# Running softmax sums of attention chunks 4 to 7 on GpSimd instead of VectorE

**Trace summary.** One profiled execution on the slowest core, in us unless ns is written; L12 is line 12 of the kernel. 1 busy time (PEld: TensorE's weight loads), 2 busy tenths in 40 slices (PEclk: granted clock), 3 DMA queues, 4 the chain that ended last, 5 costly groups with the idle time before them and its releaser, 6 DMA issues.

```text
span 1068.4 us, 15882 instructions; the slowest of 8 cores (1060.8 to 1068.4 us)
## 1 busy us (share of the span) xinstructions
PE 1014.2 (95%) x5190; PEld 481.1 (45%) x5190; DVE 483.4 (45%) x890; ACT 411.9 (39%) x671; POOL 49.0 (5%) x70
## 2 busy tenths in 40 slices
PE   3779989999999999999999999999999999999997
PEld 1444435445444544444444444444444444444443
DVE  0052758694876869575442234343122324222222
ACT  1464455664655565555252132231312312221111
POOL 3002000000001000001302010000000000000000
PEclk9999999999999999999999999999999999999999
DMA  9949673826243843438999965231112111210001
GB/s 180 174 99 160 120 158 66 192 59 155 44 106 97 182 110 94 124 100 142 218 187 190 169 110 110 91 87 50 51 59 80 40 40 40 79 40 1 1 30 69
DMA packets 121634, 109.58 MB, mean 103 GB/s; under 512 B 79699, under 2 KB 96084, under 8 KB 121556
## 3 DMA queue, kind: packets, MB, share of 16 engines
q1 hardware_dynamic: 99684, 69.23, 24.7%
q0 software_dynamic: 21872, 39.34, 22.9%
HBM read 97.56 MB, written 25.17 MB: 115 GB/s over the span
## 4 chain that ended last, share of the span: by engine, by line
PE 84%; DVE 6%; DMA 4%; issue 4%; ACT 1%; POOL 0%; DVEq 0%; ACTq 0%; POOLq 0%
PE pb L671 31%; PE pb L683 16%; PE pb L587 10%; PE pb L619 4%; PE pb L555 4%; DMA arena<-xT 4%; PE pb L594 3%; PE pb L575 3%; PE pb L458 2%; DVE st L847 2%; PE pb L470 2%; PE pb L601 2%; PE pb L418 2%; PE pb L614 1%; DVE arena L945 1%
## 5 line engine op out<-in xcount | busy, mean ns | idle before, releaser
L671 PE MATMUL pb<-arena 128*128 128x512 bf16 x1536 | 332.2, 379 | 0.0
L671 PEld LDWEIGHTS pb<-arena 128*128 128x128 bf16 x1536 | 150.3, 98 | 181.0
L1096 DVE SCALAR_TENSOR_TENSOR arena<-pb,arena 128x512 bf16<-128x512 f32 x96 | 65.9, 691 | 222.6 <-PE pb L671 187.2
L683 PE MATMUL pb<-arena 128*128 128x512 bf16 x768 | 166.4, 379 | 0.0
L820 ACT ACTIVATE arena<-pb 128x512 bf16<-128x512 f32 x96 | 56.4, 597 | 216.5 <-PE pb L671 216.4
L587 PE MATMUL pb<-arena 128*128 128x512 bf16 x512 | 122.2, 382 | 5.4 <-DVE arena L854 3.2
L683 PEld LDWEIGHTS pb<-arena 128*128 128x128 bf16 x768 | 75.1, 98 | 90.6
L847 DVE BATCH_NORM_STATS2 st<-arena 128x6 f32<-128x512 f32 x160 | 102.9, 685 | 9.4 <-DVE arena L963 1.9
L763 ACT ACTIVATE arena<-pb 128x512 bf16<-128x512 f32 (+2 forms) x144 | 78.8, 557 | 28.6 <-PE pb L458 21.6
L587 PEld LDWEIGHTS pb<-arena 128*128 128x128 bf16 x512 | 49.9, 98 | 65.7 <-issue 8.4
L1057 DVE TENSOR_TENSOR arena<-arena 128x512 f32<-128x512 f32 (+3 forms) x100 | 65.3, 653 | 25.8 <-ACT arena L763 24.5
(11 more groups left out here) (127 smaller groups left out, 870.0 us busy)
## 6 DMA issues: line engine op xcount, KB each, us to landing
arena<-x SPq DMA_DIRECT2D x7, 2048.0 KB
arena<-wgu POOLq DMA_DIRECT2D x23, 512.0 KB, 16.0
x2d<-arena SPq DMA_DIRECT2D x32, 256.0 KB, 2.6
y<-arena SPq DMA_DIRECT2D x15, 512.0 KB, 2.9
arena<-xT POOLq DMA_DIRECT2D x7, 1024.0 KB, 29.9
arena<-wdT POOLq DMA_DIRECT2D x3, 2048.0 KB, 34.7
od<-arena SPq DMA_DIRECT2D x32, 128.0 KB
arena<-od SPq DMA_DIRECT2D x16, 256.0 KB
```

What stands on the lines that cost most here:

```text
L671: mm = t.matmul(bank[:], wsb[:, ch, :], x3T[q % 2][:, ch, :], start=(ch == 0), stop=(ch == 7))
L683: mm = t.matmul(bank[:], hs[h][:, 128 * j:128 * (j + 1)], wd_blk[h // 8][:, h % 8, 512 * half:512 * (half + 1)], start=(h == 0), stop=(h = ...
L1096: v.scalar_tensor_tensor(hs[h], pb[2 * (h % 4) + 1][:], INV127, hs[h], OP.mult, OP.mult).then_inc(hs_sb, 1)
```

**Starting point.**

| What | Value |
|---|---|
| Time, median of 3 runs | 1073.13 us (1072.54 to 1076.45) |
| Profiled execution's own time | 1069.99 us |
| Its span on the slowest core | 1068.4 us |
| TensorE matmul busy | 1014.2 us, 95% |
| VectorE busy | 483.4 us, 45% |
| ScalarE busy | 411.9 us, 39% |
| GpSimd busy | 49.0 us, 5% |
| Chain that ended last | TensorE 84%, VectorE 6%, DMA 4%, issue 4%, ScalarE 1% |

**Computes.**

```python
# x: (4, 4096, 1024)
x = layernorm(x + softmax_causal((x@Wq) @ (x@Wk).T / sqrt(128)) @ (x@Wv) @ Wo)
x = layernorm(x + x + gated low-rank experts(x))     # 2 of 8 experts, rank 64, gates from one row
x = layernorm(x + retention(x))                      # (Q K^T * 0.99^(t-s)) V, transposed and reshaped
x = layernorm(x + down(silu(gate(x)) * up(x)))       # hidden 3072, int32 weights / 127
```

**Modification.** GpSimd takes over the copy that starts each sum and the adds of chunks 4 to 7; VectorE's loop loses them. The waits and the counts of `acc_sb` stay as they are. GpSimd's program, which was a list of loads, now walks the places too: the loads of `xT` for chunks 6 and 7 and of the first five weight pairs stand at fixed places between the steps, and the other loads follow after the last step.

```diff
@@ VectorE's loop over places
                 for key in r_groups(p):
                     group(key)
-                for k, j in steps_at(p):
-                    n = first_step(k) + j
-                    q0 = max(0, 128 * (j - 4 * k))
-                    pr = pt[n % 4]
-                    if k < NSUM:
-                        continue
-                    v.wait_ge(ex_sb, n + 1)
-                    if j == 0:
-                        if k >= NSUM + 2:
-                            m_ring.wait_filled(v, ("rs", k - 2))
-                        v.tensor_copy(acc[k % 2], pr).then_inc(acc_sb, 1)
-                    else:
-                        v.wait_ge(acc_sb, n - first_step(NSUM))
-                        a = acc[k % 2][:, q0:512]
-                        v.tensor_tensor(a, a, pr[:, q0:512], OP.add).then_inc(acc_sb, 1)
@@ GpSimd's program
-            for w in range(4, NW):
+            for w in (4, 5):
                 m_ring.wait_filled(g, ("v", w - 2))
                 load_x(w)
-            for h in range(21):
-                if h == 0:
+            for p in range(NP):
+                for w in (6, 7):
+                    if p == PROJ[w - 2][2] + 2:
+                        m_ring.wait_filled(g, ("v", w - 2))
+                        load_x(w)
+                if p == PROJ[7][2] + 2:
                     m_ring.wait_filled(g, ("v", 7))
+                    for h in range(5):
+                        cast(at(o_pair[h], 4 * KB), wgu[h], ld_pair[h])
+                for k, j in steps_at(p):
+                    n = first_step(k) + j
+                    q0 = max(0, 128 * (j - 4 * k))
+                    pr = pt[n % 4]
+                    if k < NSUM:
+                        continue
+                    g.wait_ge(ex_sb, n + 1)
+                    if j == 0:
+                        if k >= NSUM + 2:
+                            m_ring.wait_filled(g, ("rs", k - 2))
+                        g.tensor_copy(acc[k % 2], pr).then_inc(acc_sb, 1)
+                    else:
+                        g.wait_ge(acc_sb, n - first_step(NSUM))
+                        a = acc[k % 2][:, q0:512]
+                        g.tensor_tensor(a, a, pr[:, q0:512], OP.add).then_inc(acc_sb, 1)
+            for h in range(5, 21):
                 if h == 5:
                     m_ring.wait_filled(g, ("wo", 7, 3, 1))
                     g.wait_ge(x1T_ld, 448)
```

**Estimate beforehand.** TensorE was taken to set the pace where the adds ran. From 1073.1 us, 1.6 us of its waits for VectorE were subtracted, the GpSimd adds and moved loads costing nothing: 1071.5 us, 8 times in 10 between 1067 and 1077 us.

**Effect.** New time over old: 0.997, so close to no change.

The changed kernel took 1069.63 us, the kernel before 1072.28 us in the same series (medians of 16 runs each). The ratio is 0.997, with a 95% interval of 0.9955 to 0.9984: a small gain, 3.2 us as 0.3% of 1072.3, inside half a per cent. Every ratio and mean of timed runs here leaves out the slow runs, in which the cores of one die show a lower granted clock than the others. The profiled execution took 1067.14 us.

A forecast was written before the change was run, and what follows sets the result against it.

The forecast's parts named there:

- That TensorE sets the pace and little can be gained: From 141.0 to 447.9 us: TensorE, busy 98.4 of 100 us from 200 to 300, sets the pace; at most 7.2 us gained.
- within half a per cent as the likeliest case: Whole kernel: a time within 0.5% of the kernel before, given a chance of 0.64.
- The size of the gain: TensorE's waits for VectorE, 100 to 760 us: 1.6 us counted on, as most have other causes behind them.
- a ceiling of 7.2 us: TensorE's waits for VectorE: 4.6 us from 100 to 300 us plus 2.6 us from 300 to 760 us.
- That VectorE's idle time at the adds is off the path: VectorE's 24.5 us standing at adds until ScalarE's exponential came would end, but that idle time is not on the path.
- The GpSimd add: Adds moved to GpSimd: twice VectorE's median of 684 ns would be 1.4 us each; no row showed one.
- The rival in which the two engines stall each other: GpSimd's adds exceed 2.95 us by stalling against VectorE; at 3.4 us, to 1120 us. Slower by over 0.5%: 0.12.
- An add below about 2.5 us costs nothing: GpSimd's adds: ScalarE waits only for the sum four steps back, so adds below about 2.5 us cost nothing.
- the 2.95 us at which the prediction saw a loss: Step interval, 104 steps in 307 us: the kernel ends slower if GpSimd's adds take over 2.95 us.
- The moved loads stay off the path: Loads moved on GpSimd: under 1 us each there and needed tens of microseconds later, so off the path.

The follow-up runs named there:

- the first experiments: Four kernels built on the changed kernel (VectorE given the work back, or the wait back; no adds; each add twice), in one series: 1073.59, 1069.66, 1067.80, 1075.32 us.

**Why the prediction was right, and where its steps were off.**

**The main cause.** The kernel got 0.3% faster (ratio 0.997, 0.9955 to 0.9984) because VectorE, in the part where attention and the retention layer overlap, no longer has about 66 us of copies and adds in its queue, so that the evictions and layer sums that TensorE waits for come sooner. TensorE's waits for VectorE fell from 10.2 to 5.4 us per core, and that part of the kernel from 441.9 to 435.5 us. With a dummy operation of about the same length put back on VectorE in each of the 104 places, GpSimd still making the sums, the part took 441.1 us and the kernel 1073.59 us, 1.0014 of before: the gain was gone.

**That TensorE sets the pace and little can be gained: right.** The prediction gave 1071.5 us in a range of 1067 to 1077, within half a per cent as the likeliest case; the median was 1069.63 us. Taking 65.3 us off an engine that was busy for 74 of 100 us, beside a TensorE busy for 98 of 100, moved the end by 3.2 us. The range was wide enough to hold no gain at all, and also the kernel with doubled adds (1075.32 us), so that the number fell inside it says little for the steps below.

**The size of the gain: 1.6 us forecast, 3.2 us measured in time, 6.4 us in the stretch.** The prediction took a ceiling of 7.2 us from TensorE's waits for VectorE on one core and cut it to 1.6 us on the ground that most of these waits had other causes behind them. No row stood behind that cut, and it was too deep: of 10.2 us of waits for VectorE per core 4.8 went. Nearly all small ones vanished, and even the one of 3.2 us that it had left out as untouched (L587 waits for an eviction by VectorE's L854) fell to 2.4 us: that eviction had stood in one queue with the copy that opens the first sum. Listed waits were not the whole gain either: TensorE's busy time in the part fell by 3.0 us (427.0 to 424.0) for as many recorded matmuls.

**That VectorE's idle time at the adds is off the path: right but for about 1 us.** VectorE stood for 24.5 us at adds until ScalarE's exponentials came. With that wait put back alone, without work, the kernel kept its gain: 1069.66 us, ratio 0.9971. The part took 436.8 us instead of 435.5, and the wait for L854 was back at 3.0 to 3.1 us.

**The GpSimd add: estimated at 1.4 us, measured at 1.16 us.** The 88 full adds took 1.157 us on average and at most 1.165 us, 1.7 times VectorE's 684 ns; back to back they started 1.30 us apart. The Trainium skill, GPSIMD Engine Reference, section 3.1 "Elementwise — side-by-side cycle accounting", gives a ratio of 1.96 for an fp32 add of 2048 elements; for 512 elements, with one bf16 input, this trace shows 1.7, and the measurement decides. The rival in which the two engines stall each other did not occur: the full adds took 1.150 to 1.165 us on all cores, VectorE's statistics operation (L847) took 685 ns in both kernels, and with all 100 adds left out the kernel took 1067.80 us, ratio 0.9959, an interval that overlaps that of the changed kernel. The Trainium skill, SBUF — State Buffer, section "Who interferes with whom", says that a VectorE instruction with at most one SBUF input, outside the two-port modes, does not contend with GpSimd; these traces agree, since the large operations that remain on VectorE in this part read one tensor from SBUF each, and their durations moved by about 1% at most.

**"An add below about 2.5 us costs nothing": the path it names was free, the kernel was not.** The estimate looked at whether ScalarE would have to wait for the sum four steps back. At 1.16 us an add it was far from that: each sum was done 4.9 us or more before ScalarE wrote the tile that depends on it. Doubled adds held GpSimd for 2.6 us a step, just above the estimate and below the 2.95 us at which the prediction saw a loss. ScalarE still had 1.7 us or more in hand, and no wait for GpSimd is listed on any core, yet the kernel took 1075.32 us, ratio 1.002, 0.5% more than with single adds. With GpSimd's loads put ahead of the adds, doubled adds still cost 0.4% (0.9982 against 0.9937, intervals apart). So they cost time by a way that the prediction does not have, and for the most part not through those loads; which way it is stays open.

**"The moved loads stay off the path": not borne out.** Their data are needed late, as the prediction said, but their transfers run beside others that are needed at once. Before, GpSimd issued each of the two xT loads 7.3 to 7.6 us before the transposes of x1 on which the experts' first matmul waits, and that matmul never waited for them. In the changed kernel the distance was 4.4 and 5.0 to 5.1 us, the transposes took 7.8 and 8.9 us on average instead of 7.2, and the matmul waited 1.26 us on average and up to 3.7 us. With the loads put earlier the ratio fell from 0.9970 to 0.9937 with single adds and from 1.0020 to 0.9982 with doubled ones, and the matmul's waits from 1.26 to 0.81 us and from 3.19 to 0.53. Both pairs of intervals just overlap, so that the late loads took back about 0.3% is likely and not shown. Nor are the loads the only reason for the waits: TensorE reached the first of these matmuls 0.6 to 3.4 us sooner than before, while the first transposes landed at the same time as before (27.5 to 29.9 us after the merged weights, before 27.3 to 29.9). If the loads did cost 0.3%, that loss and a gain sized too small partly cancelled, and it was luck that the time came so near the forecast; with single adds and earlier loads the kernel took 1066.25 us, below the range.

**Why the time gained less than the stretch.** The time is that of the slowest core. Over the timed runs the mean of the eight cores' spans went from 1066.0 to 1060.6 us, by 5.4 us, but the mean of the slowest from 1071.3 to 1067.4, by 3.9 us (the "before" figures are from the 26 runs beside the first experiments). In the profiled execution the two cores that had reached the changed part last, cores 2 and 4, were also among the three that waited longest for the transposes, 2.7 and 2.6 us. That this is the reason is not shown, and why late cores would suffer more was not tried.

**What to carry to other kernels.**

Moving work to an idle engine pays by the small waits that the bottleneck has on the relieved engine, not by the busy time moved: here 65 us moved gave 6.4 us in the stretch. Count all of those waits, also those for lines that the change does not touch, since they can stand behind the moved work in one queue. If the engine that takes the work also issues DMAs, write down which transfers ran beside each load before, and try each load ahead of the new work in its queue: that version was the fastest here, though by an interval that just overlaps. And a profiled execution is one execution: two of those above, with the loads earlier, told another story than the ten and twelve timed runs of their kernels.

**What the runs showed of the hardware that was not expected.**

- Four transposing DMAs issued after a 1 MB casting load: their queue was busy for 7.16 us at a distance of 7.4 us, 10.14 us at 5.1 us and 12.19 us at 4.4 us on the same core of three kernels, and 8.04 us at 6.5 us. It is not a clean law: on other cores at 4.4 us the first group took as little as 7.2 us.
- GpSimd's add of a float32 and a bf16 tile took 1157, 915 and 681 ns (means of 512, 384 and 256 elements), so (1157 - 681) / 256 = 1.9 ns per element and a fixed part of about 0.2 us, and the full add took 1155 to 1157 ns on average in four kernels, whatever VectorE did: in the changed kernel, with the work and with the wait put back on VectorE, and with each add twice.
